# Zero columns written in the main part, and 576-byte pieces stored by the inverse

## The chip, the cores and the metric

The kernel runs on one core of one Trainium2 chip. The metric is device time in microseconds (us) of one execution. All data is 32-bit floating point.

## The reference

`x` has shape 8 x 64 x 256 x 256 (images, channels, rows, columns). Layer 0 is a convolutional attention block on it. Layer 1 is a Hartley transform that keeps 20 x 20 modes per plane, mixes channels with the weights `w1`, transforms back, blurs, and sets all columns with a frequency over a quarter to zero:

```
x_ht = dht_2d(x)
out_ht = jnp.zeros((B, Cout, H, W), dtype=x.dtype)
out_ht = out_ht.at[:, :, :M1, :M2].set(compl_mul2d(x_ht[:, :, :M1, :M2], w1))
y = dht_2d(out_ht) / (H * W)
y = gaussian_smoothing_4d(y)
freqs = jnp.fft.fftfreq(W)
mask = (jnp.abs(freqs) <= CUTOFF).astype(y.dtype)
return y * mask
```

So of the 256 columns of each output row only columns 0 to 64 and 192 to 255 (129 of them) hold values. Columns 65 to 191 are zero whatever the input is. The output is 8 x 64 planes of 256 rows of 1024 bytes, 134 MB.

## The kernel before, in words

There are three parts, one behind the other, and each part has one program per engine, with semaphores between the engines.

`prepare` folds weights. `main` goes over 4 pairs of images and 32 strips of 8 rows, 128 strips in all, software-pipelined: TensorE does the projections, attention, convolution and feed-forward of a strip, and each strip leaves column modes in the DRAM tensor `mode_columns`. SyncE (SP) has an order of its own, written out in `strip` of `main`: five loads into `xt` for the next strip, each behind a wait on TensorE or VectorE; `store`, four transfers `mode_columns<-zs` from 20 partitions each (line 460); and, except in the last pair, four loads into `xg` (line 450) for the next pair's channel sums, behind waits on `sum_ok`, `c_ps`, `p_ps[0]` and `a_ps[0]`. `zrow` is a tile of 128 x 256 zeros, there for the border rows of the convolution.

`modes_and_output` reads `mode_columns` back, mixes the modes, and calls `invert`. That goes over 8 images and 16 groups of four output planes (GO = 4), 128 groups in all. In each group TensorE does `columns` (line 1378: modes to 129 columns, for both halves of a pair of planes), ScalarE copies the result to `rr`, and TensorE does `rows` (line 1388), once for each half `hh` of the image rows, with a weight block of 128 x 128 that has zeros in one half so that it takes one plane out of the two that lie in `rr`. ScalarE copies the result of half 0 out of PSUM (lines 1274 and 1275), VectorE that of half 1, into `stage[slot][hh]`. That tile has the 128 image rows of the half on its partitions, and four planes of 256 columns in each partition. There are four slots for each half (DEEP = 4). The middle 127 columns of all eight tiles are set to zero once, ahead of the loop (lines 1297, 1298 and 1330), and stay so. SP stores each tile whole (line 1287), 128 partitions by 4 planes by 1024 bytes, in order: half 0 of group g, half 1 of group g, half 0 of group g + 1, and so on. An engine that wants a slot again waits until the store that went out of it four groups ago has landed (`stored`).

Of the kernel before, what the change touches and what calls it, by code (L numbers as in the profile page):

```python
# [47 lines left out]
KEPT = KEPT_LO + KEPT_HI  # L48
SCALE = 1.0 / C ** 0.5
# [25 lines left out]
def shape_constants():  # L75

    two_pi = 2 * np.pi
    ident = np.eye(128)

    ang = two_pi * np.outer(np.arange(W), np.arange(M)) / W  # L80
    colb = np.concatenate([np.cos(ang), np.sin(ang)], 1).reshape(2, 128, COMP).transpose(1, 0, 2)
    colb = np.stack([colb[:, 0, 0::2], colb[:, 0, 1::2]], 1)
    colb = np.pad(colb, [(0, 0), (0, 0), (0, 32 - M)])

    h = np.arange(H)[:, None, None]
    k2 = np.arange(M)[None, :, None]
# [12 lines left out]
    inv2 = np.zeros((128, 2, H))  # L99
    inv2[:64, 0], inv2[64:, 1] = inv, inv  # L100

    keep = np.r_[0:KEPT_LO, W - KEPT_HI:W]
    c = np.cos(two_pi * np.outer(m, np.arange(W)) / W)
    s = np.sin(two_pi * np.outer(m, np.arange(W)) / W)
    invc = np.zeros((128, 2, W))
    invc[0:M1, 0], invc[32:32 + M1, 0], invc[0:M1, 1], invc[32:32 + M1, 1] = c, -s, -s, -c
    invc = (invc @ blur_matrix(W).T)[:, :, keep]
    center = np.eye(C) - 1.0 / C
    return {
        "k_ident": ident, "k_colb": colb, "k_rowb": rowb.reshape(128, -1), "k_inv": inv2,  # L110
        "k_invc": invc, "k_center": np.concatenate([center, center], 1),
        "k_blurc": np.pad(blur_matrix(C).T, [(0, 128 - C), (0, 0)]),
    }

def conv_layer_then_hartley_kernel(nc, t, out):
# [6 lines left out]
    with top:  # L122
# [26 lines left out]
        main(nc, t, x_pair, comps, locals())  # L149
# [158 lines left out]
def main(nc, t, x_pair, comps, keep):  # L308

    with ExitStack() as ctx:  # L310
# [83 lines left out]
        x1f_ok, actf_ok = sems("x1f_ok", 2), sems("actf_ok", 2)  # L394
        z_ps, z_ok, z_out = sems("z_ps", 2), sems("z_ok", 2), sem("z_out")

        zv = comps.rearrange("p (s r) k m c -> (p s) m k r c", r=WS)
# [31 lines left out]
        def _(sp):  # L429
# [22 lines left out]

            def store(c2):
# [9 lines left out]
            def strip(n1, par, s, following, since=2, until=2):  # L463
# [29 lines left out]
                if following is not None and s < STRIPS - 1:  # L493
                    sp.wait_ge(sum_ok, c0)
                    gap_piece(following, s + 1, 0)
                    sp.wait_ge(c_ps, c0)
                    gap_piece(following, s + 1, 1)
                    sp.wait_ge(p_ps[0], c0)
                    gap_piece(following, s + 1, 2)
                    sp.wait_ge(a_ps[0], c0)  # L500
# [5 lines left out]
            def drain(n1):  # L506
                store(n1 - 2)
                store(n1 - 1)
                sp.wait_ge(z_out, 64 * (ALL + 1))

# [725 lines left out]
def invert(nc, t, out, banks, yblur):  # L1236

    with ExitStack() as ctx:
# [19 lines left out]
        stage = [[sb(f"stage{i}_{hh}", [128, GO, W]) for hh in range(2)] for i in range(DEEP)]  # L1258
# [7 lines left out]

        def evacuate(eng, copy, b, n16, g, hh):

            slot = g % DEEP
            eng.wait_ge(o_ps[hh], n16 + g)  # L1270
            eng.wait_ge(stored[hh][slot], (b * (GROUPS // DEEP) + (g // DEEP + 1)) * 16)  # L1271
            for oo in range(2):
                src = banks[4 + 2 * hh + oo][:, 0:2 * KEPT].rearrange("h (o w) -> h o w", w=KEPT)
                copy(stage[slot][hh][:, oo:GO:2, 0:KEPT_LO], src[:, :, 0:KEPT_LO])  # L1274
                last = copy(stage[slot][hh][:, oo:GO:2, W - KEPT_HI:W], src[:, :, KEPT_LO:KEPT])  # L1275
            last.then_inc(o_sb[hh], 1)

        @block.sync
        def _(sp):
            for dst, src in ((blurc[:], t["k_blurc"]), (inv[:], t["k_inv"]), (invc[:], t["k_invc"])):  # L1280
                sp.dma_start(dst, src).then_inc(tail_in, 16)
            with sp.Fori(0, B) as b:  # L1282
                n16 = sp.snap(b * GROUPS + 2)
                for g in range(GROUPS):
                    for hh in range(2):
                        sp.wait_ge(o_sb[hh], n16 + g)  # L1286
                        sp.dma_start(out[b, g * GO:g * GO + GO, hh * 128:hh * 128 + 128, :]  # L1287
                                     .rearrange("o h w -> h o w"), stage[g % DEEP][hh][:])\
                            .then_inc(stored[hh][g % DEEP], 16)
            for hh in range(2):  # L1290
                for slot in range(DEEP):
                    sp.wait_ge(stored[hh][slot], 16 * (B * GROUPS // DEEP + 1))

        @block.gpsimd
        def _(pool):
            for slot in range(DEEP):
                pool.memset(stage[slot][0][:, :, KEPT_LO:W - KEPT_HI], 0.0)
            pool.memset(stage[0][1][:, :, KEPT_LO:W - KEPT_HI], 0.0).then_inc(clear, 1)

        @block.vector  # L1300
        def _(v):
# [27 lines left out]
            for slot in range(1, DEEP):  # L1329
                last = v.memset(stage[slot][1][:, :, KEPT_LO:W - KEPT_HI], 0.0)  # L1330
            last.then_inc(clear, 1)
            v.sem_inc(o_sb[1], 1)
            for slot in range(DEEP):
                v.sem_inc(stored[1][slot], 16)
# [9 lines left out]
        def _(sc):  # L1344
# [4 lines left out]
            for slot in range(DEEP):  # L1349
                sc.sem_inc(stored[0][slot], 16)  # L1350
# [11 lines left out]
        def _(p):  # L1362
# [20 lines left out]
            def rows(n16, k):  # L1383
                p.wait_ge(r_sb, n16 + k)
                for hh in range(2):
                    p.wait_ge(o_sb[hh], n16 + k)
                    for oo in range(2):
                        last = p.matmul(banks[4 + 2 * hh + oo][:, 0:2 * KEPT],  # L1388
                                        inv[:, oo, hh * 128:hh * 128 + 128], rr[k % 2][:], start=True, stop=True)
# [52 lines left out]
```

## Time and profile before

| | us |
|---|---|
| median of three runs (4458.01 to 4458.72) | 4458.1 |
| the profiled execution, its own time | 4459.82 |
| span of its trace | 4458.0 |
| TensorE matmul busy in the span | 3879.2 (87%) |
| VectorE, ScalarE, GpSimd busy | 3232.3, 2920.5, 2773.4 |
| mean granted TensorE clock, share of full speed | 0.965 |

The trace is of one execution. All positions are us from the start of its span. The part `main` ends a little before 3775, the modes are transformed and mixed until about 4045, and `invert` fills the rest. The span is 1.8 us shorter than the execution's own time, and that time is 1.7 us above the median of the runs.

A row of busy times shows what each engine did; the rows of the DMA engines show a share of all 16 of them, so that 0.62 may be 16 engines busy 62% of the time, or ten busy all the time. In the DMA views a packet of data is one contiguous piece that one of the 16 engines moved. The packets of 4 bytes are the increments of a semaphore by which an engine tells that its part of a transfer is done.

### The profile page before, as it was taken

The page shows a single profiled execution, that of the slowest core. Times are in us where ns is not written, and L with a number is a line of the kernel's source. Part 1 is how long each engine was busy: PE and PEld are TensorE (multiplying, and loading weights), DVE is VectorE, ACT ScalarE, POOL GpSimd, SP SyncE. Part 2 cuts the span into 40 slices and gives each one's busy share as a digit, 9 for nine tenths or more (in the row PEclk, how much of TensorE's full clock was granted, in tenths as well). Part 3 has the DMA queues.
Part 4 walks back from the last instruction along what each step waited for, and adds up shares of the span by engine and source line. Part 5 has one row for each costly group of instructions (what it writes and reads, how often), then busy time and mean ns, then how long its engine had stood idle before and what let it go on. Part 6 is the DMA issues. An engine that isn't in the chain of part 4 may idle for free. (4 is left out here: it accounts for less than half of the span.)

```text
span 4458.0 us, 227797 instructions
## 1 busy us (share of the span) xinstructions
PE 3879.2 (87%) x99554; PEld 2433.7 (55%) x99554; DVE 3232.3 (73%) x12790; ACT 2920.5 (66%) x4823; POOL 2773.4 (62%) x1847
## 2 busy tenths in 40 slices
PE   0799999999999999989999999899999996267998
PEld 0455555555555555555555555555555554146665
DVE  0588888888888888878878888888888885055333
ACT  4677777777777777767777777766666664003444
POOL 2477777777777777767777777677777776000000
PEclk9999999999999999999999999999999998667999
DMA  9333333333333333323333333222222222945999
GB/s 305 94 100 100 100 98 100 100 100 93 100 100 100 98 100 97 102 85 103 100 96 100 98 100 103 72 64 66 63 63 63 63 62 86 290 157 194 340 340 336
DMA packets 385448, 549.64 MB, mean 123 GB/s; under 512 B 28305, under 2 KB 242609, under 8 KB 383089
## 3 DMA queue, kind: packets, MB, share of 16 engines
q1 hardware_dynamic: 382416, 521.97, 37.8%
q10 hardware_dynamic: 288, 13.11, 1.4%
q8 instruction: 764, 12.52, 1.2%
q0 software_dynamic: 1792, 0.52, 0.2%
q14 instruction: 188, 1.53, 0.1%
HBM read 358.27 MB, written 176.16 MB: 120 GB/s over the span
## 5 line engine op out<-in xcount | busy, mean ns | idle before, releaser
L733 DVE SCALAR_TENSOR_TENSOR act_h<-bank,rstd,ffn_b 128x64 f32<-128x64 f32 x4096 | 808.8, 275 | 477.6 <-PE bank L799 477.0
L519 POOL TENSOR_TENSOR rstd<-vare,minus_half 128x16 f32<-128x16 f32 x256 | 744.4, 2908 | 564.6 <-DVE vare L724 564.6
L799 PE MATMUL bank<-xt,conv_w 64*32 64x512 f32 (+1 forms) x18432 | 1068.1, 595 | 20.1 <-issue 18.9
L533 POOL TENSOR_TENSOR act_f<-act_h 128x1024 f32<-128x1024 f32 x256 | 599.5, 2364 | 312.5 <-ACT act_h L630 312.5
L799 PEld LDWEIGHTS bank<-xt,conv_w 64*32 64x32 f32 x18432 | 426.6, 106 | 556.8 <-issue 543.1
L711 DVE BATCH_NORM_STATS2 stats<-x1t 128x6 f32<-128x64 f32 x4096 | 543.0, 211 | 102.6 <-ACT x1t L625 98.9
L612 ACT ACTIVATE hid<-bank,conv_b 128x512 f32<-128x512 f32 x256 | 161.9, 684 | 679.9 <-PE bank L799 679.9
L533 POOL TENSOR_TENSOR x1f<-x1t 128x1024 f32<-128x1024 f32 x256 | 600.1, 2364 | 0.0
L523 POOL TENSOR_TENSOR prob<-prob,rden 128x512 f32<-128x512 f32 x512 | 517.4, 1038 | 17.1 <-DVE rden L704 17.1
L799 PE MATMUL bank<-ffn_w,x 64*64 64x64 f32 x16384 | 313.9, 221 | 87.3 <-issue 86.6
L799 PEld LDWEIGHTS bank<-xw,g 64*64 64x64 f32 x16384 | 278.9, 136 | 182.9 <-issue 182.4
L799 PE MATMUL bank<-val_w,xw 64*64 64x64 f32 x16384 | 314.9, 223 | 65.6 <-issue 63.0
L799 PE MATMUL bank<-xw,g 64*64 64x64 f32 x16384 | 315.3, 223 | 55.9 <-issue 39.9
L742 DVE SCALAR_TENSOR_TENSOR x<-bank,x_b,xt 128x512 f32<-128x512 f32 x512 | 349.8, 745 | 11.2 <-PE bank L799 11.2
L589 ACT ACTIVATE g<-bank,g_b 64x512 f32<-64x512 f32 x512 | 349.2, 682 | 6.5
L618 ACT ACTIVATE probT<-bank 128x512 f32<-128x512 f32 x512 | 277.7, 598 | 108.1 <-PE bank L882 108.1
L799 PEld LDWEIGHTS bank<-ffn_w,x 64*64 64x64 f32 x16384 | 276.8, 135 | 118.2 <-issue 118.2
L625 ACT ACTIVATE x1t<-bank 128x512 f32<-128x512 f32 x512 | 277.9, 595 | 91.7 <-PE bank L913 88.6
L688 DVE TENSOR_REDUCE mx<-bank 128x8 f32<-128x512 f32 x512 | 326.7, 680 | 15.4 <-PE bank L799 15.4
L913 PEld LDWEIGHTS bank<-ident,x 128*128 128x128 f32 x2048 | 219.1, 141 | 207.3 <-issue 111.2
L799 PEld LDWEIGHTS bank<-val_w,xw 64*64 64x64 f32 x16384 | 277.2, 136 | 93.4 <-issue 89.9
L694 DVE TENSOR_TENSOR prob<-bank,mx 128x512 f32<-128x512 f32 x512 | 327.8, 682 | 0.0
(144 smaller groups left out, 6696.6 us busy)
## 6 DMA issues: line engine op xcount, KB each, us to landing
xt<-in_x SPq DMA_DIRECT2D x624, 256.0 KB, 2.9
out<-stage SPq DMA_DIRECT2D x256, 512.0 KB, 8.0
xg<-in_x SPq DMA_DIRECT2D x384, 256.0 KB, 2.9
mode_columns<-zs SPq DMA_DIRECT2D x512, 80.0 KB
work<-mode_columns SPq DMA_DIRECT2D x40, 1024.0 KB, 10.8
xs<-in_x SPq DMA_DIRECT2D x8, 4096.0 KB, 20.8
w<-in_w ACTq DMA_DIRECT2D x2, 6400.0 KB, 55.2
xt<-in_x SPq DMA_DIRECT2D x8, 384.0 KB, 3.1
```

The costliest lines, as they stand in the source:

```text
L519: pool.tensor_tensor(rstd[:, q], vare[:, q], minus_half[:], ALU.pow).then_inc(rstd_ok[q], 1)
L523: pool.tensor_tensor(prob[:, q, a], prob[:, q, a], rden[:, q, a].unsqueeze(2).to_broadcast([128, 8, 64]), ALU.mult).then_inc(s_nrm[q][a], 1)
L533: pool.tensor_tensor(dst[:, k], src[:, 0], src[:, 1], op).then_inc(done[k], 1)
L589: last = sc.activation(g[a * C:a * C + C, high:high + 8].rearrange("c k w -> c (k w)"), bank[B_G[j][1]][b, :], ACT.Identity, bias=g_b[b])
L618: last = sc.activation(probT[:, q, a].rearrange("s m e t -> s (m e t)"), bank[B_P[q][a]][:], ACT.Identity)
L625: sc.activation(x1t[par][:, q, 4 * k:4 * k + 4].rearrange("w h c -> w (h c)"), bank[B_T[q][k]][:], ACT.Identity).then_inc(t_ok[q][k], 1)
L688: v.tensor_reduce(mx[:, q, a], bank[B_S[q][a]][:].rearrange("w (k s) -> w k s", k=8), AX_X, ALU.max)\
L694: v.tensor_tensor(prob[:, q, a], bank[B_S[q][a]][:].rearrange("w (k s) -> w k s", k=8), mx[:, q, a].unsqueeze(2).to_broadcast([128, 8, 64] ...
L711: last = v.bn_stats(stats[:, q, h, a, :], x1t[par][:, q, h, a * C:a * C + C])
L733: last = v.scalar_tensor_tensor(out=act_h[:, q, h, a * C:a * C + C], in0=bank[B_F[q][a]][:, h * C:h * C + C], scalar=rstd[:, q, h, a:a + 1 ...
L742: last = v.scalar_tensor_tensor(out=x1[:, :, at], in0=bank[B_A[q][k]][:].rearrange("c (h w) -> c h w", h=WS), scalar=x1_b[:], in1=xt[par][ ...
L799: return p.matmul(o, l, r, start=start, stop=stop, skip_group_check=True)
```

## The change

In `main`, SP issues four more transfers in each strip, `zero_columns(c0, 0)` to `(c0, 3)`. Each writes zeros from `zrow` into columns 80 to 191 of 256 of the 1024 rows of four output planes: 256 pieces of 448 bytes. 128 strips by four planes are all 512 planes. Each stands directly ahead of an `xg` load; the waits of those loads on `c_ps`, `p_ps[0]` and `a_ps[0]` now stand ahead of the zero transfer, and are there in the last pair too, where there are no `xg` loads.

In `invert` a row of `stage` has 144 columns: first the output's columns 192 to 255 of one image row, then columns 0 to 79 of the next image row. In DRAM these lie next to each other, so that each is one piece of 576 bytes. The rows of the image are shifted by one for the first of these (`np.roll` on `inv`). The very first piece of a plane, which has only columns 0 to 79, and the very last, which has only columns 192 to 255, sit together in partition 0 of half 0 and go out in two small transfers of four pieces each. Half 0's main store so begins at partition 1 (`low = 1`) and has 127 partitions; half 1's has 128. `STORES` counts the three transfers of half 0. `rows` now uses two weight blocks (shifted and not) of 64 rows each, for 64 and for 65 columns of two planes, eight matmuls a group instead of four. Each engine copies with two operations of 258 elements instead of four of 128 or 130. The memsets cover 15 columns rather than 127.

The diff, cut to what matters:

```diff
+ZERO_LO, ZERO_HI = 80, 192
+WRITTEN = KEPT_HI + ZERO_LO
@@ shape_constants
-    inv2 = np.zeros((128, 2, H))
-    inv2[:64, 0], inv2[64:, 1] = inv, inv
-    keep = np.r_[0:KEPT_LO, W - KEPT_HI:W]
+    inv2 = np.stack([np.roll(inv, 1, 1), inv], 1)
+    inv2 = np.concatenate([inv2, inv2], 0)
+    keep = np.r_[W - KEPT_HI:W, 0:KEPT_LO]
@@ main, SP
+            def zero_columns(n1, piece):
+                n = n1 - 1 if isinstance(n1, int) else sp.snap(n1 - 1)
+                rows = slice(256 * piece, 256 * piece + 256)
+                sp.dma_start(out_rows[n, rows, ZERO_LO:ZERO_HI].rearrange("(q r) w -> q r w", q=128),
+                             zrow[:, 0:ZERO_HI - ZERO_LO].unsqueeze(1).to_broadcast([128, 2, ZERO_HI - ZERO_LO]))\
+                    .then_inc(zeros_out, 16)
...
-                if following is not None and s < STRIPS - 1:
+                zero_columns(c0, 0)
+                more = following is not None and s < STRIPS - 1
+                if more:
                     sp.wait_ge(sum_ok, c0)
                     gap_piece(following, s + 1, 0)
-                    sp.wait_ge(c_ps, c0)
+                sp.wait_ge(c_ps, c0)
+                zero_columns(c0, 1)
+                if more:
                     gap_piece(following, s + 1, 1)
...
+                sp.wait_ge(zeros_out, 64 * ALL)
@@ invert
-        stage = [[sb(f"stage{i}_{hh}", [128, GO, W]) for hh in range(2)] for i in range(DEEP)]
+        stage = [[sb(f"stage{i}_{hh}", [128, GO, WRITTEN]) for hh in range(2)] for i in range(DEEP)]
+        STORES = (48, 16)
+        quarters = out.rearrange("b o h (f e) -> b o (h f) e", e=64)
...
             for oo in range(2):
-                src = banks[4 + 2 * hh + oo][:, 0:2 * KEPT].rearrange("h (o w) -> h o w", w=KEPT)
-                copy(stage[slot][hh][:, oo:GO:2, 0:KEPT_LO], src[:, :, 0:KEPT_LO])
-                last = copy(stage[slot][hh][:, oo:GO:2, W - KEPT_HI:W], src[:, :, KEPT_LO:KEPT])
+                last = copy(stage[slot][hh][:, oo:GO:2, 0:KEPT],
+                            banks[4 + 2 * hh + oo][:, 0:2 * KEPT].rearrange("h (o w) -> h o w", w=KEPT))
...
                     for hh in range(2):
                         sp.wait_ge(o_sb[hh], n16 + g)
-                        sp.dma_start(out[b, g * GO:g * GO + GO, hh * 128:hh * 128 + 128, :]
-                                     .rearrange("o h w -> h o w"), stage[g % DEEP][hh][:])\
-                            .then_inc(stored[hh][g % DEEP], 16)
+                        low = 1 - hh
+                        q0 = 4 * (128 * hh + low) - 1
+                        sp.dma_start(quarters[b, at, q0:q0 + 4 * (128 - low), :]
+                                     .rearrange("o (p f) e -> p o (f e)", f=4)[:, :, 0:WRITTEN],
+                                     stage[slot][hh][low:128]).then_inc(stored[hh][slot], 16)
+                        if hh == 0:
+                            sp.dma_start(out[b, at, 0:1, 0:ZERO_LO].rearrange("o h w -> h o w"),
+                                         stage[slot][0][0:1, :, KEPT_HI:WRITTEN]).then_inc(stored[0][slot], 16)
+                            sp.dma_start(out[b, at, H - 1:H, W - KEPT_HI:W].rearrange("o h w -> h o w"),
+                                         stage[slot][0][0:1, :, 0:KEPT_HI]).then_inc(stored[0][slot], 16)
...
-                    for oo in range(2):
-                        last = p.matmul(banks[4 + 2 * hh + oo][:, 0:2 * KEPT],
-                                        inv[:, oo, hh * 128:hh * 128 + 128], rr[k % 2][:], start=True, stop=True)
+                    for part, cols in ((0, slice(0, KEPT_HI)), (1, slice(KEPT_HI, KEPT))):
+                        for oo in range(2):
+                            half = slice(64 * oo, 64 * oo + 64)
+                            last = p.matmul(
+                                banks[4 + 2 * hh + oo][:, 0:2 * KEPT].rearrange("h (o w) -> h o w", w=KEPT)[:, :, cols],
+                                inv[half, part, hh * 128:hh * 128 + 128],
+                                rr[k % 2][half].rearrange("q (o w) -> q o w", w=KEPT)[:, :, cols],
+                                start=True, stop=True, skip_group_check=True)
```

On SP, in a strip in the middle of `main`, there stood before (in brackets the semaphores on which an instruction waits; the sizes are partitions, or pieces, by elements):

```order
L446 DMA xt<-in_x 128x512 [waits x1_ok1]
L446 DMA xt<-in_x 128x512 [waits s_ps0]
L446 DMA xt<-in_x 128x512 [waits s_ps1]
L446 DMA xt<-in_x 128x512 [waits v_ps1]
L446 DMA xt<-in_x 128x512 [waits f_ps0]
L460 DMA mode_columns<-zs 20x8x128 [waits z_ok1,z_ok0]
L460 DMA mode_columns<-zs 20x8x128 x3
L450 DMA xg<-in_x 128x512 [waits sum_ok]
L450 DMA xg<-in_x 128x512 [waits c_ps]
L450 DMA xg<-in_x 128x512 [waits p_ps0]
L450 DMA xg<-in_x 128x512 [waits a_ps0]
```

Now there stands, from the `mode_columns` stores of such a strip on:

```order
L471 DMA mode_columns<-zs 20x8x128 [waits z_ok1,z_ok0]
L471 DMA mode_columns<-zs 20x8x128 x3
L460 DMA out<-zrow 256x1x112
L454 DMA xg<-in_x 128x512 [waits sum_ok]
L460 DMA out<-zrow 256x1x112 [waits c_ps]
L454 DMA xg<-in_x 128x512
L460 DMA out<-zrow 256x1x112 [waits p_ps0]
L454 DMA xg<-in_x 128x512
L460 DMA out<-zrow 256x1x112 [waits a_ps0]
L454 DMA xg<-in_x 128x512
```

One zero transfer has moved in ahead of each `xg` load, and has taken over its wait in three of the four places. The `xt` loads keep their order and their waits.

On SP, in the loop of `invert` (`stage_0` and `stage_1` are the tiles of half 0 and half 1), one group and the start of the next were before:

```order
L1287 ISA
L1287 DMA out<-stage_0 128x4x256
L1287 ISA
L1287 DMA out<-stage_1 128x4x256
L1286 REGISTER_ALU
```

and are now:

```order
L1312 ISA
L1312 DMA out<-stage_0 127x4x144
L1316 REGISTER_ALU
L1316 DMA out<-stage_0 4x1x80
L1318 ISA
L1318 DMA out<-stage_0 4x1x64
L1312 ISA
L1312 DMA out<-stage_1 128x4x144
```

Half 0's store has lost a partition and 112 of its 256 columns, and the two small transfers have come between it and half 1's store, which keeps 128 partitions.

## Rows read from the trace of the kernel before

**Rows 1.** Busy time by stretch: us, engines' busy us (instructions), clock, DMA share, GB/s.

```profile
core 0: us, PE busy (x) PEld busy (x) DVE busy (x) ACT busy (x) POOL busy (x), PEclk, DMA share, GB/s
1000.00:3700.00 2700.00, 2501.65 (x70463) 1544.63 (x70467) 2228.86 (x9011) 1981.85 (x3015) 2040.37 (x1335) 0.99 0.30 87
...
4050.00:4458.00 408.00, 384.26 (x3736) 275.70 (x3731) 149.83 (x567) 181.82 (x640) 0.00 (x0) 0.98 1.01 329
```

**Rows 2.** Waits in 4060 to 4458: who waited for whom, us, times, longest.

```profile
DVE stage L1274 <- DMA out<-stage: 195.0, 93, 3.4
ACT stage L1346 <- DMA out<-stage: 102.4, 78, 2.2
ACT stage L1346 <- PE tb L1388: 54.4, 49, 2.2
DVE stage L1274 <- PE tb L1388: 48.8, 29, 4.0
```

**Rows 3.** The chain that ended last, start of `invert`: start, us, what.

```profile
4060.70 1.94 PE tb L1388 x8
4063.40 1.94 PE tb L1388 x8
...
4076.83 1.94 PE tb L1388 x8
```

**Rows 4.** DMA in 4100 to 4400, 1024-byte stores of 128 partitions.

```profile
DMA packets 102699, 101.98 MB, mean 340 GB/s; under 512 B 3117, under 2 KB 102699, under 8 KB 102699
...
q1 hardware_dynamic: 102699, 101.98, 104.0%
...
out<-stage SPq DMA_DIRECT2D x196, 512.0 KB, 8.0
```

**Rows 5.** DMA in 3749 to 3753, four stores of 20 partitions, 512-byte pieces.

```profile
DMA packets 681, 0.34 MB, mean 86 GB/s; under 512 B 40, under 2 KB 680, under 8 KB 680
...
q1 hardware_dynamic: 680, 0.33, 40.6%
...
mode_columns<-zs SPq DMA_DIRECT2D x4, 80.0 KB
```

**Rows 6.** Busy time in the middle of those stores, columns as in rows 1.

```profile
3750.00:3751.00 1.00, 1.00 (x82) 1.00 (x71) 0.59 (x4) 0.00 (x0) 1.00 (x1) 1.00 0.62 109
```

**Rows 7.** The page's DMA queues and issues: 64-partition loads of `w`.

```profile
q10 hardware_dynamic: 288, 13.11, 1.4%
...
w<-in_w ACTq DMA_DIRECT2D x2, 6400.0 KB, 55.2
```

**Rows 8.** DMA in 3782 to 3784, loads in 4096-byte pieces.

```profile
DMA packets 218, 0.84 MB, mean 422 GB/s; under 512 B 12, under 2 KB 12, under 8 KB 218
...
q1 hardware_dynamic: 218, 0.84, 102.8%
```

**Rows 9.** SP's transfers in the trace, by line: ns min/median/max to issue.

```profile
L1287 SPq DMA_DIRECT2D out<-stage x256: 372/1267/2128, 4060.6 to 4449.7; - x128
...
L460 SPq DMA_DIRECT2D mode_columns<-zs x512: 286/332/1573, 201.9 to 3768.2; - x171
```

**Rows 10.** SP's waits in 160 to 3700.

```profile
SPq L446 <- PE bank L799: 1243.7, 498, 16.7
SPq L450 <- PE bank L799: 748.0, 184, 6.3
SPq L446 <- DVE x L742: 663.1, 123, 15.2
```

**Rows 11.** Groups by line and form in 4045 to 4458: busy us, mean ns.

```profile
L1388 PE MATMUL tb<-rr,inv 128*128 128x258 f32 x1024 | 273.8, 400 | 8.8 <-DVE stage L1275 1.8 <-ACT stage L1346 1.2
...
L1346 ACT ACTIVATE rr<-tb 128x258 f32<-128x258 f32 x128 | 49.9, 390 | 69.4 <-PE tb L1378 66.0
...
L1297 POOL MEMSET stage<- 128x508 f32 x3 | 1.4, 521 | 0.0
```

More of the change, by code:

```diff
@@ L148, in conv_layer_then_hartley_kernel @@
         prepare(nc, t, x_pair, locals())
-        main(nc, t, x_pair, comps, locals())
+        main(nc, t, x_pair, comps, out, locals())
         modes_and_output(nc, t, comps, out, locals())
@@ L305, in _, with main @@
                 mm(pD[a * C:a * C + C, 3 * C:3 * C + 1], ow_t[:], vb[:], a == 1)
-def main(nc, t, x_pair, comps, keep):
+def main(nc, t, x_pair, comps, out, keep):
     with ExitStack() as ctx:
@@ L394, in main @@
         x1f_ok, actf_ok = sems("x1f_ok", 2), sems("actf_ok", 2)
+        zeros_out = sem("zeros_out")
         z_ps, z_ok, z_out = sems("z_ps", 2), sems("z_ok", 2), sem("z_out")
+        out_rows = out.rearrange("b (s o) h w -> (b s) (o h) w", o=B * C // ALL)
         zv = comps.rearrange("p (s r) k m c -> (p s) m k r c", r=WS)
@@ L492, in strip @@
                     store(c2)
-                if following is not None and s < STRIPS - 1:
+                zero_columns(c0, 0)
+                more = following is not None and s < STRIPS - 1
+                if more:
                     sp.wait_ge(sum_ok, c0)
                     gap_piece(following, s + 1, 0)
-                    sp.wait_ge(c_ps, c0)
+                sp.wait_ge(c_ps, c0)
+                zero_columns(c0, 1)
+                if more:
                     gap_piece(following, s + 1, 1)
-                    sp.wait_ge(p_ps[0], c0)
+                sp.wait_ge(p_ps[0], c0)
+                zero_columns(c0, 2)
+                if more:
                     gap_piece(following, s + 1, 2)
-                    sp.wait_ge(a_ps[0], c0)
+                sp.wait_ge(a_ps[0], c0)
+                zero_columns(c0, 3)
+                if more:
                     gap_piece(following, s + 1, 3)
@@ L1270, in evacuate @@
             eng.wait_ge(o_ps[hh], n16 + g)
-            eng.wait_ge(stored[hh][slot], (b * (GROUPS // DEEP) + (g // DEEP + 1)) * 16)
+            eng.wait_ge(stored[hh][slot], (b * (GROUPS // DEEP) + (g // DEEP + 1)) * STORES[hh])
             for oo in range(2):
-                src = banks[4 + 2 * hh + oo][:, 0:2 * KEPT].rearrange("h (o w) -> h o w", w=KEPT)
-                copy(stage[slot][hh][:, oo:GO:2, 0:KEPT_LO], src[:, :, 0:KEPT_LO])
-                last = copy(stage[slot][hh][:, oo:GO:2, W - KEPT_HI:W], src[:, :, KEPT_LO:KEPT])
+                last = copy(stage[slot][hh][:, oo:GO:2, 0:KEPT],
+                            banks[4 + 2 * hh + oo][:, 0:2 * KEPT].rearrange("h (o w) -> h o w", w=KEPT))
             last.then_inc(o_sb[hh], 1)
@@ L1284, in _ @@
                 for g in range(GROUPS):
+                    at, slot = slice(g * GO, g * GO + GO), g % DEEP
                     for hh in range(2):
                         sp.wait_ge(o_sb[hh], n16 + g)
-                        sp.dma_start(out[b, g * GO:g * GO + GO, hh * 128:hh * 128 + 128, :]
-                                     .rearrange("o h w -> h o w"), stage[g % DEEP][hh][:])\
-                            .then_inc(stored[hh][g % DEEP], 16)
+                        low = 1 - hh
[8 more added lines that the diff above has]
+                                         stage[slot][0][0:1, :, 0:KEPT_HI]).then_inc(stored[0][slot], 16)
             for hh in range(2):
                 for slot in range(DEEP):
-                    sp.wait_ge(stored[hh][slot], 16 * (B * GROUPS // DEEP + 1))
+                    sp.wait_ge(stored[hh][slot], STORES[hh] * (B * GROUPS // DEEP + 1))
         @block.gpsimd
@@ L1296, in _ @@
             for slot in range(DEEP):
-                pool.memset(stage[slot][0][:, :, KEPT_LO:W - KEPT_HI], 0.0)
-            pool.memset(stage[0][1][:, :, KEPT_LO:W - KEPT_HI], 0.0).then_inc(clear, 1)
+                pool.memset(stage[slot][0][:, :, KEPT:WRITTEN], 0.0)
+            pool.memset(stage[0][1][:, :, KEPT:WRITTEN], 0.0).then_inc(clear, 1)
         @block.vector
@@ L1329, in _ @@
             for slot in range(1, DEEP):
-                last = v.memset(stage[slot][1][:, :, KEPT_LO:W - KEPT_HI], 0.0)
+                last = v.memset(stage[slot][1][:, :, KEPT:WRITTEN], 0.0)
             last.then_inc(clear, 1)
@@ L1333, in _ @@
             for slot in range(DEEP):
-                v.sem_inc(stored[1][slot], 16)
+                v.sem_inc(stored[1][slot], STORES[1])
             v.wait_ge(clear, 2)
@@ L1349, in _ @@
             for slot in range(DEEP):
-                sc.sem_inc(stored[0][slot], 16)
+                sc.sem_inc(stored[0][slot], STORES[0])
             sc.wait_ge(clear, 2)
```

## The prediction

> **What bounds the kernel now.** I read the busy time by stretch first [rows 1]. In `main` TensorE is busy 2501.65 of 2700 us while the DMA engines stand at a share of 0.30: whatever is put on the DMA engines there has room. From 4050 on it is the other way round. The DMA share is 1.01, at 329 GB/s, and TensorE's 384 of 408 us are no proof against that, since the waits [rows 2] show both copying engines held by the stores: VectorE waited 195.0 us and ScalarE 102.4 us for a stage tile to be stored, against 48.8 and 54.4 us for TensorE. The chain of waits shows the pace that TensorE has when no slot is missing: in the first groups `rows` starts at 4060.70, 4063.40 and so on to 4076.83, seven groups in all, 16.13 us for six steps, 2.69 us a group [rows 3]. The whole of `invert` from the first store at 4060.6 [rows 9] to the end of the span at 4458.0 takes 397.4 us for 128 groups, 3.10 us a group. So the stores bound it, by 0.41 us a group over TensorE.
>
> **How a transfer is spread over the 16 engines.** This decides the case. The view of the DMA engines in 4100 to 4400 [rows 4] has 196 stores of 128 partitions with 3117 packets under 512 bytes, 15.9 each. These are the 4-byte semaphore increments, one for each engine that has a part of the transfer: 16. The two loads of 64 partitions make 288 packets, of 51,200 bytes (13.11 MB over 256) and the rest small: 256 of data and 32 increments, 16 each [rows 7]. The four stores of 20 partitions have 40 small packets, ten each [rows 5], and while nothing else moves the DMA share is 0.62, which is 10 of 16 [rows 6]. So 20 partitions went to ten engines, two on each, although 16 were there. In all three kinds each engine has the same number of partitions: 8, 4 and 2. My reading is that a transfer goes to as many engines, at most 16, as divide its partitions evenly. 127 is a prime. By this reading half 0's main store, 127 partitions of four pieces, goes to one engine, all 508 pieces of it.
>
> The Trainium skill says so in "DMA: Bandwidth & Descriptors", under "Why a DMA increments its semaphore by 16 and not by 1": for transfers issued like these the engine count is the largest number up to 16 that divides both sides' slowest dimension, and it lists 127 partitions as going to one. By that rule the sum is the 6320 us below; by a sharing with a remainder, which the same rows allow (rival A), it is 4403. The ten of rows 5 agree with the rule, and no run here has shown 127.
>
> **The change part by part.**
>
> *The stores of `invert`.* On the engine that carries half 0's main store a group now is 508 pieces of it, 32 of half 1's (512 over 16) and 2 of the small transfers (four pieces each, spread one by one by the same reading), 542 pieces. The trace has no 576-byte piece. Time of a piece on one engine, in wall time of a stretch with all engines busy: for 1024 bytes 300 us x 16 over 99,582 data packets (102,699 less 3117) = 48.2 ns [rows 4]; for 4096 bytes 2 us x 16 over 206 = 155.3 ns [rows 8]. That is 107.1 ns for 3072 bytes more, 0.0349 ns a byte, and 48.2 - 448 x 0.0349 = 32.6 ns at 576 bytes. A bound below is bytes alone at the load rate, 422 GB/s over 16 = 26.4 GB/s [rows 8], 21.8 ns. Bounds above are the 512-byte stores, 0.406 x 16 x 4 us over 640 data packets = 40.6 ns [rows 5], and, as the far end, the 48.2 ns of a 1024-byte piece. Nearest in size are the 512-byte pieces, but they came out of 20 neighbouring partitions by ten engines at once, while the 1024-byte ones came out of all partitions as here; I take 32.6 ns, between them, and keep 21.8 and 40.6 (48.2 as the far end) for the range. So 542 x 32.6 ns = 17.7 us a group, and 2262 us for 128 groups, in place of 397.4.
>
> Four slots let SP run three groups ahead, so this engine is never without work. Half 1's stores have 16 shares, one of them on the slow engine, in the queue behind the 508 pieces; half 1's slots come free at the same pace, and VectorE, ScalarE and TensorE, whose own pace is 2.69 us a group, stand idle for most of 17.7. This hides everything else in `invert`.
>
> *Matmuls and copies of `invert`.* Eight matmuls of 128 or 130 columns for four of 258 (two records each in the trace: x1024, 400 ns mean, 273.8 us) [rows 11]. The columns are the same in number; doubling the instructions at an unchanged 400 ns would add 273.8 us in all, 2.14 us a group, and running two halves of the array at once would save up to half of that. The copies halve in number; one of 258 elements takes 390 ns, as that into `rr` does [rows 11], so two in place of four save time. Cost: nothing, from either end, beside 17.7 us.
>
> *Memsets.* Five of 521 ns on GpSimd ahead of TensorE's start [rows 11] shrink from 508 to 60 elements: up to 2.6 us saved, at least nothing. I take 1.5 us.
>
> *Zero transfers.* 512 transfers of 256 pieces, 131,072 pieces. At the 512-byte pieces' 40.6 ns that is 5.3 ms of engine time, over 16 engines 333 us in the some 3570 us of `main`: the DMA share rises from 0.30 to about 0.39 and stays far from 1. 128 and 256 are multiples of 16, so these use all engines. SP's time: each store of 160 pieces takes 332 ns to issue [rows 9]; four with twice the bytes between bounds of 0.29 and 1.57 us each add 1.1 to 6.3 us a strip, and SP waited 1243.7 + 748.0 + 663.1 us in these 126 strips or so, 21 us each [rows 10]. What is behind them is the `xg` load, needed a strip later, and the next `xt` load, which waits for VectorE's `x` at the strip's end. Cost nothing; if the cover is gone, some 0.5 us of lateness in a strip, 64 us. Below nothing is excluded, for no work leaves `main`.
>
> **Sum.** Against the profiled execution: 4459.8 - 397.4 + 2262 - 1.5 = 6323 us. The median of the runs is 1.7 us below that execution: 6321, and I say 6320.
>
> **Rivals.**
>
> *A. The partitions are shared out with a remainder.* Rows 5 and 7 would also fit "equal shares rounded up": 20 over 16 is two each on ten engines, and 127 would then be eight each on 15 engines and seven on the last. Nothing in the trace excludes this; for it speaks only that no transfer from these queues had a count for which the two differ. Then a group is 1028 pieces over 16 engines, 64.3 x 32.6 ns = 2.1 us (2.6 at 40.6 ns), the stores cease to bind, and TensorE's 2.69 us does: 128 x 2.69 = 344 us, 53 us less, 1.5 us off for the memsets: 4403 us. This is the one that comes out faster. It decides wherever no engine gets more than 2.69 us / 32.6 ns = 82 pieces of a group, and it would lose its gain only if the doubled matmuls cost TensorE over 0.41 us a group.
>
> *B. The spread goes by the four planes.* If the count came from the dimension of planes, half 0's store would be on four engines with 127 pieces each: 127 + 32 + 2 = 161 pieces x 32.6 ns = 5.25 us a group, 672 us: 4731 us. Against it: all stores here have four planes or eight blocks inside a partition, and went to 16 and ten engines.
>
> *C. One engine, at the slow end.* If one queue can't keep one engine as full as rows 4 shows, or the 40.6 ns of rows 5 is the cost of a short piece, a group is 542 x 40.6 ns = 22.0 us, 2817 us, 6876 us in all. For it: these are the only short stores in the trace. Against: they share few partitions.
>
> *D. One engine, at the fast end.* 21.8 ns is 1512 us: 5571. Against it stands the fixed part that both 48.2 and 155.3 ns need: 1024 bytes at 26.4 GB/s would be 38.8 ns.
>
> **How the numbers follow.** The forecast (one engine, 28 to 37 ns a piece) has 0.55, C 0.2, D or what lies between it and 28 ns 0.09, A 0.12, B 0.04. A measurement of this kernel tells 0.2%, 9 us, from no change. Faster is A alone less the cases in which the matmuls or the zeros eat its gain: 0.10; same 0.02; slower 0.88. The range leaves out A and B (0.16) and the outermost ends of C and D: 5850 us (25.8 ns: 542 x 25.8 x 128 = 1790 us) to 6950 us (41.7 ns). The likeliest case's own range is 6000 to 6630.
>
> **What would show it.** In the changed kernel's trace: the stretch of `invert` with a DMA share near 1/16 (0.07 to 0.12, since half 1's pieces are on all engines) and near 33 GB/s (295 + 293 KB in 17.7 us), landing of half 0's stores at tens of us, TensorE busy under a sixth of it, and ScalarE and VectorE waiting for `out<-stage`. Half 0's main store should have one small packet and each small transfer four: 1 + 4 + 4 + 16 = 25 a group. `main` should end within 20 us of where it did, at a share near 0.39. The prediction is wrong if that DMA share is near 0.6 or higher, or the small packets are near 16 for each main store; then A holds. A landing of half 0's store other than three to four groups' time would say that the queue isn't kept full.

## The result, and the profile after

| | before | changed |
|---|---|---|
| median | 4458.4 us (4 runs, 4458.0 to 4467.1) | 6195.6 us (4 runs, 6182.6 to 6201.0) |
| ratio to before, 95% interval | | 1.3895, 1.3871 to 1.392 |
| the profiled execution, span of its trace | 4459.8, 4458.0 | 6201.0, 6199.2 |
| first store of `invert` at | 4060.6 | 4076.9 |
| `invert` from there to the end, a group | 397.4, 3.10 | 2122.3, 16.58 |

The change makes the kernel 39% slower. All of it but some 16 us is in `invert`. The busy time by stretch of the changed kernel, columns as in [rows 1]:

```profile
1000.00:3700.00 2700.00, 2495.41 (x69787) 1536.00 (x69784) 2199.34 (x8934) 1962.17 (x2986) 2025.55 (x1325) 0.99 0.37 103
4080.00:6199.00 2119.00, 421.07 (x4574) 343.38 (x4572) 122.71 (x300) 118.73 (x376) 0.00 (x0) 0.53 0.13 36
```

The second line answers to the last of [rows 1]. The DMA share is 0.13 where it was 1.01, and 36 GB/s where there were 329, and yet the copying engines wait for stores more than ever (columns as in [rows 2]):

```profile
ACT stage L1376 <- DMA out<-stage: 1933.3, 124, 15.9
DVE stage L1296 <- DMA out<-stage: 1929.1, 124, 15.9
```

Low share and long waits for landing together point to engines that are not all in use. A share of 0.13 is two engines out of 16 on average, which fits one that is always busy and fifteen that are busy for a moment in each group. TensorE, idle for most of this stretch, is granted 0.53 of its full clock there, against 0.98 before: it is at the lower of its two levels, 1.2 GHz, for 1969 of the 2119 us. The DMA view from 4200 to 6100 answers to [rows 4]:

```profile
DMA packets 120958, 67.86 MB, mean 36 GB/s; under 512 B 3795, under 2 KB 120951, under 8 KB 120951
...
q1 hardware_dynamic: 120951, 67.76, 12.6%
...
out<-stage SPq DMA_DIRECT2D x115, 288.0 KB, 4.1
out<-stage SPq DMA_DIRECT2D x115, 285.8 KB
```

At 16.58 us a group there are some 115 groups in 1900 us, and 3795 small packets are 33 a group. Eight of them are data, the pieces of 320 and 256 bytes of the small transfers. The other 25 are increments: 1 for half 0's main store, 4 and 4 for the small ones, 16 for half 1's.

SP's instructions from 5000 on show where a group's time goes on the issuing side (start, us, what):

```profile
5002.22 0.91 SPq L1312 DMA_DIRECT2D out<-stage  x2
5003.32 14.67 SPq L1316 DMA_DIRECT2D out<-stage  x1
...
5018.19 0.62 SPq L1318 DMA_DIRECT2D out<-stage  x1
5019.01 0.91 SPq L1312 DMA_DIRECT2D out<-stage  x2
```

The two at line 1312 are half 1's store of one group and half 0's of the next. The small transfer behind it takes 14.67 us to issue, and the chain that ended last puts 28.9% of the span on that line. It looks as if the small transfer were slow. The experiment without small transfers, below, shows that it only stands behind the 508 pieces of one DMA engine.

### The profile page after: what moved, and what is told of

It reads as the page before. It is cut to its first block and busy times, and to the rows that moved or that the text cites. A ratio compares the mean times of both kernels' runs of the same rounds, so it can differ in the third digit from the quotient of the medians.

```text
span 6199.2 us, 231126 instructions
## 1 busy us (share of the span) xinstructions
PE 3939.1 (64%) x100578; PEld 2516.1 (41%) x100578; DVE 3195.0 (52%) x12534; ACT 2859.9 (46%) x4567; POOL 2773.2 (45%) x1847
## 5 line engine op out<-in xcount | busy, mean ns | idle before, releaser
L1420 PE MATMUL tb<-rr,inv 64*128 64x128 f32 (+1 forms) x2048 | 263.4, 431 | 1617.5 <-ACT stage L1376 1528.2
L1296 DVE COPY stage<-tb 128x258 f32<-128x258 f32 x256 | 98.5, 427 | 1933.6 <-DMA out<-stage 1929.1
L1376 ACT ACTIVATE stage<-tb 128x258 f32<-128x258 f32 x256 | 86.8, 394 | 1934.9 <-DMA out<-stage 1933.3
L1420 PEld LDWEIGHTS tb<-rr,inv 64*128 64x128 f32 x2048 | 229.0, 320 | 1667.1 <-issue 1574.9
```

Source lines behind the costliest of these rows:

```text
L1420: last = p.matmul(banks[4 + 2 * hh + oo][:, 0:2 * KEPT].rearrange("h (o w) -> h o w", w=KEPT)[:, :, cols], inv[half, part, hh * 128:hh * 1 ...
```

## The experiments

Twelve kernels ran, on several chips. Those without the small transfers or without the zeros leave a part of the output unwritten. On these chips the kernel before took 4438 to 4489 us, so each ratio is to the runs of before on the same chip. In the table the last two columns come from the trace: from the first store of `invert` to the end of the span, and that over 128.

| kernel | median, us | ratio, 95% interval | `invert`, us | a group, us |
|---|---|---|---|---|
| 112 + 15 partitions | 4569.0 | 1.0174, 1.014 to 1.0207 | 452.8 | 3.54 |
| 126 + 1 partitions | 4598.3 | one run | 481.6 | 3.76 |
| before, with 127 + 1 partitions | 7031.6 | one run | 2937.6 | 22.95 |
| 127, no small transfers | 6176.0 | one run | 2117.4 | 16.54 |
| 112 + 15, small ones by GpSimd | 4372.2 | 0.9841, 0.9801 to 0.9882 | 310.9 | 2.43 |
| 112 + 15, no small transfers | 4357.4 | 0.9803, 0.9771 to 0.9835 | 294.0 | 2.30 |
| as the one by GpSimd, no zeros in `main` | 4353.4 | 0.9803, 0.977 to 0.9835 | 310.8 | 2.43 |
| as the one by GpSimd, 128-row weights | 4482.4 | 0.9988, 0.9971 to 1.0005 | 367.4 | 2.87 |
| before, with zeros in `main` | 4504.3 | 1.0047, 1.0026 to 1.0069 | | |
| the same again | 4510.5 | 1.0062, 1.0044 to 1.0081 | | |
| before, with 16-byte zero pieces | 4508.4 | 1.0055, 1.0033 to 1.0076 | | |
| before, one zero transfer a strip | 4456.8 | 1.0009, 0.9996 to 1.0022 | | |

**The store of 127 partitions, split.** In the changed kernel:

```diff
-                        low = 1 - hh
-                        ...
-                                     stage[slot][hh][low:128]).then_inc(stored[hh][slot], 16)
+                        for low, high in (((1, 113), (113, 128)) if hh == 0 else ((0, 128),)):
+                            ...
+                                         stage[slot][hh][low:high]).then_inc(stored[hh][slot], 16)
-        STORES = (48, 16)
+        STORES = (64, 16)
```

> The changed kernel with one edit: half 0's main store of 127 partitions goes out as two stores, of 112 and of 15 partitions; the bytes, pieces and all else stay. Theory (a store goes to as many engines, at most 16, as divide its partitions evenly; 127 gave one engine and that alone made the kernel slow): 112 goes to 16 engines and 15 to 15, small packets a group 16 + 15 + 4 + 4 + 16 = 55, no engine gets more than 28 + 4 + 32 + 2 = 66 pieces, 66 x 31 ns = 2.05 us a group. invert then goes at TensorE's, ScalarE's or SP's pace, 2.1 to 2.7 us a group, 270 to 345 us, and with main some 16 us longer than before the time is 4345 to 4420 us. Rival (the 576-byte pieces at a 1024-byte pitch, or the extra small stores, are slow in themselves): half 0's pieces are not faster for being split, 16.6 us a group, about 6200 us, or anything above 4800.

Measured: 4569 us. Splitting one transfer in two, with the same bytes and pieces, takes 1627 us off the changed kernel's median (across two chips whose kernels before differ by 31 us). So the 127 partitions are the cause, and the rival (slow pieces) is out. But the forecast for the rest was missed. The group takes 3.54 us, not 2.1 to 2.7, and the kernel is still slower than before. This is its DMA view from 4200 to 4340, and SP's instructions from 4303.53 on:

```profile
DMA packets 43550, 23.73 MB, mean 170 GB/s; under 512 B 2520, under 2 KB 43550, under 8 KB 43550
...
q1 hardware_dynamic: 43550, 23.73, 61.7%
```

```profile
4303.53 1.58 SPq L1312 DMA_DIRECT2D out<-stage  x3
4305.30 0.67 SPq L1316 DMA_DIRECT2D out<-stage  x1
4306.17 0.62 SPq L1318 DMA_DIRECT2D out<-stage  x1
4307.00 1.57 SPq L1312 DMA_DIRECT2D out<-stage  x3
```

The DMA share is 0.62, so the DMA engines do not bind. SP goes through its five transfers with pauses of about 0.2 us only, and begins again every 3.47 us: SP's issue is the bound. The two transfers of four pieces each, with 2.3 of 590 KB, take half of that time (0.67 + 0.62 us and the gaps around them, some 1.7 of 3.47). 2520 small packets in 140 us are 62.5 a group of 3.47 us, 8 of data and 54.5 increments; 55 were expected.

**126 + 1 partitions.** The same edit with `((1, 127), (127, 128))`.

> The changed kernel with half 0's main store cut into 126 partitions and 1 partition. Theory (the count is the largest number up to 16 that divides the partitions): 126 = 14 x 9 goes to 14 engines, 36 pieces each, small packets a group 14 + 4 + 4 + 4 + 16 = 42; the busiest engine gets 36 + 32 + 3 = 71 pieces, 2.2 us; 4345 to 4430 us. Rival 1 (shares rounded up, 126 over 16 is eight each): 16 engines, 44 small packets. Rival 2 (a power of two, or a divisor of 16, that goes into the partitions: 126 gives 2, 20 would give 4): 2 engines, 252 + 32 pieces, 8.8 us a group, 5190 us; 20 partitions had ten engines before, which speaks against it already.

```profile
DMA packets 39825, 21.95 MB, mean 157 GB/s; under 512 B 1884, under 2 KB 39825, under 8 KB 39825
...
out<-stage SPq DMA_DIRECT2D x38, 288.0 KB, 2.5
...
out<-stage SPq DMA_DIRECT2D x37, 1.2 KB
```

38, 38, 38, 37 and 37 transfers of the five kinds are 37.6 groups in these 140 us, so 1884 small packets are 50.1 a group. Less 8 of data that is 42: 14 + 4 + 4 + 4 + 16. Shares rounded up would give 44, powers of two 30. The time, 4598 us in one run, is above the 4345 to 4430 that I expected, and the reason just told fits: SP issues five transfers here too, without a longer pause, and begins again every 3.71 us (4302.14 and 4305.85 in its timeline).

**127 partitions of 1024 bytes.** The kernel before, with half 0's store cut into partitions 1 to 127 and partition 0.

> The kernel before with one edit: half 0's store goes out as two, of partitions 1 to 127 and of partition 0, still in 1024-byte pieces. Theory (127 partitions go to one engine): 508 + 32 + 1 = 541 pieces a group on one engine at 48 ns or, alone on its engine, at a 576-byte piece's 31 ns plus 448 bytes at 0.035 ns, 47 ns: 25 to 26 us a group, 3250 to 3330 us for invert, 7310 to 7400 us in all, small packets a group 1 + 4 + 16 = 21. Rival (the slowness comes from the 576-byte pieces or from the small transfers' place in the queue): 4458 to 4700 us.

Measured: 7032 us, so the slowness needs neither the 576-byte pieces nor the transfers of four 320- or 256-byte pieces. The view from 4200 to 6900 has 21.0 small packets a group, as expected:

```profile
DMA packets 123180, 123.70 MB, mean 46 GB/s; under 512 B 2478, under 2 KB 123173, under 8 KB 123173
...
out<-stage SPq DMA_DIRECT2D x118, 508.0 KB
```

The time was missed by 278 us and more: 22.95 us over 541 pieces is 42.4 ns a piece, below the 47 to 48 expected. With all 16 engines at work a 1024-byte piece took 48.2 ns [rows 4].

**The small transfers left out of the changed kernel.** Lines 1316 to 1319 taken away, `STORES = (16, 16)`.

> The changed kernel, one store of 127 partitions for half 0, without the two small transfers (the same pieces not written). The chain of the changed kernel puts 29% of its span on the issue of the first small transfer, 14.4 us each. Theory (that issue only stands behind the one engine's full queue): the wait moves to half 1's store and the time stays within 60 us of the changed kernel, 6120 to 6240 us. Rival (the small transfer behind the one-engine store is itself what costs): 4400 to 5000 us.

Measured: 6176 us. The chain now has the wait at line 1312, half 1's store, by line 32.2% of the span. Its pieces on that line reach 15.37 us, as this one:

```profile
4104.56 15.37 SPq L1312
```

So the 28.9% at line 1316 were the place where SP stood, not the cause. Whatever SP issues next behind the one-engine store is held; that it waits for room in that engine's queue is how I read it. This kernel also counts the engines most plainly, as it has two stores a group. From 4200 to 6100:

```profile
DMA packets 119259, 67.66 MB, mean 36 GB/s; under 512 B 1955, under 2 KB 119253, under 8 KB 119253
```

No data piece is under 512 bytes here, so 1955 increments over some 115 groups are 17 a group: 16 for the store of 128 partitions and one for that of 127.

**The small transfers by GpSimd.** In the kernel with 112 + 15:

```diff
+            with pool.Fori(0, B) as b:
+                ...
+                    pool.wait_ge(o_sb[0], n16 + g)
+                    pool.dma_start(out[b, at, 0:1, 0:ZERO_LO].rearrange("o h w -> h o w"),
+                                   stage[slot][0][0:1, :, KEPT_HI:WRITTEN]).then_inc(edge[slot], 16)
+                    pool.dma_start(out[b, at, H - 1:H, W - KEPT_HI:W].rearrange("o h w -> h o w"),
+                                   stage[slot][0][0:1, :, 0:KEPT_HI]).then_inc(edge[slot], 16)
```

> The kernel with 112 + 15 partitions, with the two small transfers of a group (four pieces each, from one partition) issued by GpSimd, idle in invert, instead of SP; the same bytes. In the kernel with 112 + 15 SP issued without a pause in invert, 3.47 us a group: 1.57 for the three wide stores, 0.67 and 0.62 for the small two, the rest between them. Theory (with the one-engine store gone SP's issue is the bound): SP needs 1.75 us a group, the next bound is TensorE at 2.1 to 2.5 us or the DMA engines at 2.05, and the time falls by 128 x (3.47 - 2.3) = 150 us against the 112 + 15 kernel, to about 0.02 under the kernel before (ratio 0.975 to 0.985). Rival (latency of a slot, or the number of transfers in flight, sets 3.5 us): the pace stays above 3.2 us and the ratio above 1.008.

ScalarE's wait for a slot counts these two on a semaphore of their own, `edge`. Measured: ratio 0.9841, 66 us below the kernel before, and it computes the whole output. The pace is 2.43 us a group. The stretch from 4150 to 4300 says what binds now:

```profile
4150.00:4300.00 150.00, 134.36 (x2365) 112.28 (x2367) 68.10 (x156) 83.70 (x190) 64.37 (x127) 1.00 0.94 248
```

DMA share 0.94, TensorE 134.36 of 150: stores and matmuls are close to each other. The waits of this stretch put the stores first, and SP's timeline from 4249.78 on shows its issues stretched by them:

```profile
DVE stage L1299 <- DMA out<-stage: 71.6, 46, 2.7
ACT stage L1388 <- PE tb L1432: 31.6, 36, 1.8
ACT stage L1388 <- DMA out<-stage: 25.2, 27, 1.9
```

```profile
4249.78 6.21 SPq L1315 DMA_DIRECT2D out<-stage  x8
```

SP has no pause here either, but it now takes 0.78 us for a store, where three took 1.57 us in the kernel with 112 + 15. So SP is in the chain again, held by nearly full DMA engines and not by the number of its transfers. The rival (a slot's latency) is out: the pace fell from 3.54 to 2.43 with the same slots and the same bytes.

> The kernel with 112 + 15 partitions without the two small transfers (columns 0 to 79 of row 0 and 192 to 255 of row 255 of each plane aren't written). If SP's issue is the bound there, the pace is as in the kernel where GpSimd issues them, within 0.1 us a group: ratio 0.973 to 0.985. If GpSimd's transfers hurt the DMA engines or VectorE, this one is faster than that one by more than 15 us.

The same without any small transfer (the eight pieces of a group aren't written): 4357 us against 4372, intervals 0.9771 to 0.9835 and 0.9801 to 0.9882 that overlap. The 2.30 against 2.43 us a group in one trace each speak for a small price of GpSimd's transfers, up to 17 us, but the runs do not settle it.

**128-row weights.** In the kernel with GpSimd's small transfers, `inv` has zeros in one half of each block again, and `rr` is read whole:

```diff
-                                inv[half, part, hh * 128:hh * 128 + 128],
-                                rr[k % 2][half].rearrange("q (o w) -> q o w", w=KEPT)[:, :, cols],
+                                inv[:, part, oo, hh * 128:hh * 128 + 128],
+                                rr[k % 2][:].rearrange("q (o w) -> q o w", w=KEPT)[:, :, cols],
```

> The kernel with 112 + 15 partitions and the small transfers on GpSimd, with rows made of 128-row weight blocks that are half zeros, as before, but still eight matmuls of 128 or 130 columns a group. There the sixteen matmul records of a group took 1.16 us with 64-row blocks, against eight in 2.01 us before. Theory (two 64-row blocks work side by side, and that is part of the gain of invert): rows take 2.0 to 2.4 us a group again, with columns 2.8 to 3.2, and the time comes up by 40 to 90 us, ratio to before 0.99 to 1.005. Rival (invert's pace is set by the stores alone, at 2.4 us): within 15 us of the 64-row kernel, ratio 0.98 to 0.988.

Measured: ratio 0.9988, the gain is gone. From 4150 to 4400 TensorE has no idle time and the DMA share falls:

```profile
4150.00:4400.00 250.00, 249.72 (x3239) 226.86 (x3239) 108.04 (x215) 91.67 (x261) 87.75 (x174) 1.00 0.74 205
```

The matmuls themselves, first with 64-row blocks (the kernel with GpSimd's small transfers), then with 128-row blocks, both at the full clock:

```profile
4251.26 1.16 PE L1432 MATMUL tb<-rr,inv 64*128 64x128 f32 x16
```

```profile
4250.49 2.05 PE L1432 MATMUL tb<-rr,inv 128*128 128x128 f32 x16
```

The same number of records and of columns, 1.16 against 2.05 us. My reading is that two 64-row blocks in different halves of the array run side by side for most of their time; a run with all blocks in one half, which would show whether a 64-row block is faster by itself, wasn't made. Either way the change's new matmuls, which I counted at nothing, are a gain of their own, 0.9 us of TensorE's time a group, that only a working store can show. The smaller stores with 128-row weights still take `invert` from 397.4 to 367.4 us, where TensorE binds at 2.87 us a group; the zero transfers' 20 us, told next, take most of that back. The other 57 us, down to 310.9, come with the 64-row blocks.

**The zero transfers.** The kernel before, with `zero_columns` in `main` and nothing else of the change:

> The kernel before with the zero transfers in main added (512 of 256 pieces of 448 bytes, with the waits as in the changed kernel) and its invert untouched, so that columns 80 to 191 are written twice. Theory: the later start of invert in the changed kernel (first store at 4076.9 us instead of 4060.6) is the price of the zero transfers, so the time rises by 10 to 25 us, 4470 to 4483 us. Rival (main's length varies by itself from program to program, the transfers are hidden): within 5 us of the kernel before.

> The kernel before with the full zero transfers in main, once more, on the chip of the next kernel: ratio to before 1.003 to 1.006 as it was (1.0047).

Measured: 1.0047 and 1.0062, by these ratios 21 and 28 us. The kernel with GpSimd's small transfers gives the same from the other side:

> The kernel with 112 + 15 partitions and the small transfers on GpSimd, without the zero transfers in main (columns 80 to 191 aren't written). Theory (zeros cost main some 15 us, and invert's gain does not depend on them): 10 to 25 us below the same kernel with them. Rival (no cost in main): the same time within 5 us.

Without zeros 4353 against 4372 us, and in the traces `invert` starts at 4037.9 against 4057.0, 19.1 us earlier, with the same 310.8 and 310.9 us for itself. So the zeros cost `main` some 20 us, as the changed kernel's first store at 4076.9, 16.3 us late, had suggested. Next, `ZERO_HI = 84`, so that each piece has 16 bytes:

> The kernel before with the same 512 zero transfers in main, at the same places and with the same waits, but of columns 80 to 83 only, 16 bytes a piece instead of 448. Theory (SP is in time, and the zeros cost by what they hold up in the DMA engines): most of the cost goes with the bytes, ratio 1.000 to 1.002. Rival (the cost is the issue of four more transfers a strip, or the number of pieces): ratio as with full zeros, 1.004 to 1.006.

Measured: 1.0055. My theory fell: with 1/28 of the bytes the cost is the same. It was left to tell the number of pieces from SP's side:

```diff
+                if piece > 0:
+                    return
+                sp.dma_start(out_rows[n, :, ZERO_LO:ZERO_HI].rearrange("(q r) w -> q r w", q=128),
+                             zrow[:, 0:ZERO_HI - ZERO_LO].unsqueeze(1).to_broadcast([128, 8, ZERO_HI - ZERO_LO]))\
+                    .then_inc(zeros_out, 16)
```

> The kernel before with the full zeros in main as one transfer of 1024 pieces a strip, ahead of the first xg load, in place of four of 256, and SP's waits as in the kernel before; the same bytes and pieces. Since 16-byte pieces cost as much as 448-byte ones, two readings are left. If the cost (1.0047 and 1.0062) is that of SP's issues and waits between the loads, it falls to a quarter or less: ratio 0.999 to 1.002. If it goes with the number of pieces in the DMA engines (131,072 either way), or with the time they hold up loads and instruction fetches, it stays: ratio 1.004 to 1.008.

Measured: 1.0009, 0.9996 to 1.0022, with the same bytes and the same 131,072 pieces. So neither bytes nor pieces cost anything measurable in `main` when they go out at one place in the strip. The cost lies with issuing four transfers a strip, one ahead of each `xg` load, or with the waits that moved to them. SP's waits of the kernel with zeros (second run), and then of the one with one transfer, both in 160 to 3700:

```profile
SPq L449 <- DVE x L761: 176.3, 118, 3.1
```

```profile
SPq L449 <- DVE x L755: 643.2, 123, 14.5
```

They answer to the third of [rows 10], 663.1 us. With four transfers SP comes later to the wait ahead of the first `xt` load, though in 118 strips still before what it waits for. How that turns into 20 us of TensorE's time is not shown by a wait row. Which does it, the number of issues, their places among the `xg` loads or the moved waits (in the last pair of images they are new), wasn't tried apart. The kernel with GpSimd's small transfers and one zero transfer a strip, which by these numbers would come to some 0.98, wasn't tried either.

## Why the prediction came out as it did

Forecast 6320 us, measured 6195.6; range 5850 to 6950. The two misses have opposite signs: `invert` took 139.7 us less than the 2262, and the part ahead of it 17.8 us more than forecast (first store 16.3 us later, forecast 1.5 earlier). Together that is -121.9 us, the difference between 6323 and the profiled execution's 6201.

*What bounds the kernel before*: the stores, by 0.41 us a group over TensorE's 2.69. This held. With the stores made cheap and 128-row weights kept, `invert` went from 3.10 to 2.87 us a group, with TensorE busy all the time; with 64-row weights it went to 2.43. The 2.87 is for eight matmuls; the four of the kernel before weren't run with cheap stores.

*One engine for 127 partitions*: right, and shown four ways: 25 increments a group in the changed kernel, 17 without its small transfers, a 1024-byte store of 127 partitions that is slow in the kernel before, and 1627 us gone when 127 becomes 112 + 15. The two readings that [rows 5, 7] left open are told apart by 126 partitions: 42 increments, so 14 engines. "DMA: Bandwidth & Descriptors" of the Trainium skill, section "Why a DMA increments its semaphore by 16 and not by 1", picks the largest number of engines up to 16 that divides the slowest dimension (longer than 1) of both sides. 126 partitions on 14 engines, 112 and 15 on 31 together (54.5 increments a group, less 24), and 127 on one agree with it. The small-packet count forecast, 25 a group, left out that the eight data pieces of the small transfers are under 512 bytes as well; the trace has 33.

*The time of a piece*: mis-sized. I took 32.6 ns from a line through stretches with all 16 engines busy; measured are 2122.3 us over 128 x 542 = 30.6 ns. A lone engine was faster than one of 16 under full load: 42.4 against 48.2 ns for 1024 bytes. At 576 bytes the full-load figure is not the 32.6 of my line either. The kernel with GpSimd's small transfers moved some 60,000 data pieces from 4200 to 4340 at a DMA share of 0.93, which makes about 35 ns each (16 x 140 us x 0.93 over the pieces). So the line came out too low for the load that it stood for, the lone engine was faster than that load, and the two errors partly cancelled. That 32.6 came within 7% of 30.6 is in part luck. The slow-end case C (40.6 ns) and its short-store reason are out: 20 partitions to ten engines gave 40.6 ns, one engine over all partitions 30.6.

*Three groups ahead*: this step failed as a picture. SP did not run ahead. It stood 14.4 us at each small transfer, and half 1's stores, issued only when little was left ahead of them, landed in 4.1 us. Without the small transfers half 1's stores entered earlier and landed in 20.4 us, at the same pace of 16.5 us a group, so the engine lost nothing by SP's standing still. The traces give no landing time for half 0's stores, so that sign of the prediction stays unread.

*The signs*: three of them missed a little. The DMA share was 0.13, not 0.07 to 0.12. TensorE was busy a fifth of the stretch (421 of 2119 us), not under a sixth; I had left out its clock, which stood at 0.53. The last `mode_columns` store was issued 24.9 us later than before (3793.1 against 3768.2), not within 20. None changes the reading.

*Matmuls at no cost*: right in the changed kernel, where they are hidden. I had left a gain from running two halves at once open; it is 0.9 us a group.

*Zero transfers at no cost*: wrong. The bound I named for lost cover was 64 us; it cost about 20. The share rose to 0.37 in 1000 to 3700 (0.39 forecast) and is harmless, as I said; SP's slack of 21 us a strip was read as cover for anything SP does. That is the step that failed: the transfers cost time when issued as four a strip, and none that can be measured as one.

*Rival A's price*: with the stores on all engines I gave 4403 us by TensorE's pace. The kernel with 112 + 15 shows 1.0174 times before instead of some 0.988. The step that I did not price was SP's issue: two more transfers in a loop of 3 us. The change's own spread, had 127 gone to 16 engines, would have had four transfers. An estimate from the 3.47 us of five, less a third of the 1.57 for the wide three, is 2.9 to 3.0 us a group, so that `invert` would have gained some 20 us and the zeros would have taken them; that is argued, not run. The stores' own 2.1 us were too low as well: with a DMA share of 0.94 the pace was 2.43.

## What to carry to other kernels

Count the partitions of a transfer before its bytes: if they have no divisor near 16, many DMA engines do nothing; the signs in a profile are a low DMA share beside long waits for landing, and few semaphore packets per transfer. Cut such a transfer into parts that divide (112 + 15), and then sum the issuing engine's time a loop, since a transfer of four pieces costs it as much as one of 500; give such transfers to an idle engine. A long time at an issue in the chain of waits names the place, not the cause: look at what was issued just before.

## What the runs showed of the hardware

- A store of 127 partitions ran on one DMA engine and of 126 on 14, and stores of 112 and 15 on 31 together, by the increments in the traces.
- One engine alone moved 576-byte pieces in 30.6 ns and 1024-byte pieces in 42.4 ns; with 16 at work one needed about 35 and 48.2 ns.
- SP's issue was held behind a store on one engine: 14.4 us for a transfer of four pieces behind 508 pieces on one engine, 0.67 us without that. At a DMA share of 0.94 over all engines a wide store took 0.78 us to issue. In the kernel with 112 + 15 wide stores took a median of 0.40 us, the four-piece ones 0.67 and 0.62 us; from GpSimd 0.50 us.
- Sixteen matmul records of 64 rows by 128 columns in alternating halves of the array took 1.16 us, of 128 rows 2.05 us.
- Four small transfers a strip between other loads cost `main` some 20 us whether they wrote 448 or 16 bytes a piece, and one transfer with the same pieces cost nothing that can be measured.
- TensorE was granted 0.53 of its full clock in the stretch in which it was busy a fifth of the time, and 0.98 in the same part of the kernel before.
